# Comparing looked-up row numbers in PSUM in a recommendation kernel, with its useless matmuls moved

## The diff under test

Three of the four looked-up couples (0, 1 and 2) are compared straight from the PSUM tile that TensorE wrote; the copy to SBUF stays for couple 4 alone. The useless matmuls ahead of the spreading become two instead of five, and two more stand right behind the spreading. TensorE's waits for the copies shrink to one ahead of the second item, which overwrites the row numbers of couple 4.

```diff
-WARM_UP, SPACED_FROM, SPACER = 5, 3, 200
+WARM_UP, WARM_KEEP, SPACED_FROM, SPACER = 2, 2, 3, 200
+COMPARED_IN_PSUM = 3
...
-        looked_ids = sb("looked_ids_sb", [P, NL, WIDE])
+        looked_ids = sb("looked_ids_sb", [P, NL - COMPARED_IN_PSUM, WIDE])
...
-            for n in range(NL):
+            for n in range(COMPARED_IN_PSUM, NL):
                 act.wait_ge(ids_spread, n + 1)
-                act.copy(looked_ids[:, n, :], T[:, WIDE * n:WIDE * (n + 1)]).then_inc(ids_ready, 1)
+                act.copy(looked_ids[:, n - COMPARED_IN_PSUM, :], T[:, WIDE * n:WIDE * (n + 1)]).then_inc(ids_ready, 1)
...
-                dve.wait_ge(ids_ready, n + 1)
+                if n < COMPARED_IN_PSUM:
+                    dve.wait_ge(ids_spread, n + 1)
+                    ids = T[:, WIDE * n:WIDE * (n + 1)]
+                else:
+                    dve.wait_ge(ids_ready, n - COMPARED_IN_PSUM + 1)
+                    ids = looked_ids[:, n - COMPARED_IN_PSUM, :]
                 for t in range(SLICES):
                     i = SLICES * n + t
                     if i >= ONEHOTS:
                         dve.wait_ge(onehot_used, i - ONEHOTS + 1)
-                    dve.tensor_scalar(onehot[:, i % ONEHOTS, :], looked_ids[:, n, :],
+                    dve.tensor_scalar(onehot[:, i % ONEHOTS, :], ids,
                                       row_of[:, t:t + 1], None, ALU.is_equal).then_inc(onehot_made, 1)
...
+            for _ in range(WARM_KEEP):
+                pe.matmul(turn[:, 0:B], zeros[:, 0:P], zeros, start=True, stop=True)
             for n in range(NI):
                 for F in turn_before.get(n, ()):
                     turn_couple(F)
-                if n < 2:
-                    pe.wait_ge(ids_ready, min(2 * n + 2, NL))
+                if n == 1:
+                    pe.wait_ge(ids_ready, NL - COMPARED_IN_PSUM)
                 bilinear(n)
```

## What the kernel has to compute

```python
e = jnp.stack([tbl_f[ids[:, f]] for f in range(40)], axis=1)      # 2048 x 40 x 64
z = jnp.einsum('bie,fie,bif->bi', e[:, row], param, e[:, col])     # 780 pairs row < col
h = jnp.concatenate([z, dense_ctx], axis=1)                        # 2048 x 796
h = jnp.maximum(h @ W_top1 + b_top1, 0.0)                          # 512
h = jnp.maximum(h @ W_top2 + b_top2, 0.0)                          # 256
y = h @ W_top3
```

## The kernel as it stood

| | |
|---|---|
| median of 3 runs | 209.56 us (209.24 to 214.73) |
| profiled execution, its own time | 209.23 us |
| its span, slowest core | 207.7 us (cores: 206.7 to 207.7) |
| TensorE (PE) busy | 196.4 us, 95% |
| VectorE (DVE) busy | 134.5 us, 65% |
| ScalarE (ACT) busy | 44.9 us, 22% |
| GpSimd (POOL) busy | 95.1 us, 46% |
| granted TensorE clock, 6.5 to 8.2 us | 1.00 |
| granted TensorE clock, 8.2 to 9.2, 9.2 to 10.2, 10.2 to 11.2 us | 0.55, 0.50, 0.50 |
| granted TensorE clock, 11.2 to 12.2 us, 12.2 to 13.4 us | 0.74, 1.00 |

### One profiled run, no edit

The page is one execution under the profiler, slowest core; times in us unless marked ns, Lnnn a source line. Parts: engine busy times, 40 slices in busy tenths (PEclk is TensorE's granted clock), DMA queues, the critical chain, the costliest instruction groups (busy, mean ns, idle before and its releaser), DMA issues.

```text
span 207.7 us, 4160 instructions; the slowest of 8 cores (206.7 to 207.7 us)
## 1 busy us (share of the span) xinstructions
PE 196.4 (95%) x1470; PEld 119.5 (58%) x1470; DVE 134.5 (65%) x139; ACT 44.9 (22%) x119; POOL 95.1 (46%) x130
## 2 busy tenths in 40 slices
PE   6699799999988989999999999999999998999995
PEld 5375446466463652755646376463756655648682
DVE  1798698769495592794939679296794949630000
ACT  3315627333033030403030033100304000010032
POOL 3898888888888888888881000000000000000000
PEclk9789999999999999999999999999999999999999
DMA  5999914447995143251433324040000000000000
GB/s 94 258 273 357 319 47 126 120 120 201 284 279 144 59 129 116 32 200 33 122 124 107 104 84 125 0 126 3 0 3 0 0 0 5 0 0 3 0 0 0
DMA packets 9102, 20.75 MB, mean 100 GB/s; under 512 B 2301, under 2 KB 2574, under 8 KB 9082
## 3 DMA queue, kind: packets, MB, share of 16 engines
q1 hardware_dynamic: 6570, 18.19, 27.9%
q0 software_dynamic: 2048, 2.10, 5.8%
q10 hardware_dynamic: 464, 0.19, 0.6%
HBM read 20.48 MB, written 0.00 MB: 99 GB/s over the span
## 4 chain that ended last, share of the span: by engine, by line
PE 77%; DVE 9%; issue 9%; DMA 2%; SPq 1%; DVEq 1%; ACT 0%; ACTq 0%
PE T L480 37%; PE z L500 21%; DVE prod L422 9%; PE turn L450 7%; PE turn L511 3%; PE T L511 2%; DMA looked_tables<-tbl 2%; PE turn L460 2%; PE T L497 2%; PE z L450 2%; PE T L550 2%; SPq L291 1%; PE T L556 0%; PE turn L514 0%; PE T L514 0%
## 5 line engine op out<-in xcount | busy, mean ns | idle before, releaser
L422 DVE TENSOR_TENSOR prod<-T,p 128x1024 f32<-128x1024 f32 x95 | 110.3, 1217 | 44.8 <-PE T L480 31.5
L480 PE MATMUL T<-pT,w 64*128 64x256 f32 x780 | 103.0, 392 | 3.1 <-DVE prod L422 1.9
L480 PEld LDWEIGHTS T<-pT,w 64*128 64x128 f32 x780 | 74.4, 186 | 29.8 <-issue 25.8
L332 POOL DMA_INDIRECT stage<-tbl,idx x64 | 61.7, 964 | 12.9 <-POOL spacer L342 9.0
L500 PE MATMUL z<-prod,consts_sb 128*32 128x512 f32 x380 | 47.1, 595 | 0.0
L342 POOL TENSOR_TENSOR spacer<-spacer 128x200 f32<-128x200 f32 x61 | 32.8, 537 | 1.1
L364 ACT COPY pT<-turn 128x256 f32<-128x256 f32 x17 | 6.3, 372 | 102.2 <-PE turn L460 74.7
L500 PEld LDWEIGHTS z<-prod,consts_sb 128*32 128x32 f32 x380 | 12.1, 109 | 28.1 <-issue 28.1
L370 ACT COPY p<-turn 32x256 f32<-32x256 f32 x68 | 24.7, 363 | 0.8
L405 DVE TENSOR_SCALAR onehot<-looked_ids_sb,row_of_sb 128x512 f32<-128x512 f32 x32 | 18.2, 641 | 3.2 <-issue 3.2
L450 PE MATMUL turn<-onehot,looked_tables 125*64 125x256 f32 x96 | 14.1, 428 | 2.5 <-issue 1.6
(11 more groups left out here) (37 smaller groups left out, 47.2 us busy)
## 6 DMA issues: line engine op xcount, KB each, us to landing
w<-param SPq DMA_DIRECT2D x25, 512.0 KB, 3.8
looked_tables<-tbl SPq DMA_DIRECT2D x8, 224.0 KB
w_sb<-w SPq DMA_DIRECT2D x7, 256.0 KB
stage<-tbl,idx POOLq DMA_INDIRECT x64
w<-param SPq DMA_DIRECT2D x2, 256.0 KB
w_sb<-w SPq DMA_DIRECT2D x1, 512.0 KB
looked_tables<-tbl SPq DMA_DIRECT2D x8, 26.0 KB
w<-param SPq DMA_DIRECT2D x1, 128.0 KB, 3.3
```

The lines of the kernel that those rows point to most:

```text
L332: pool.indirect_dma_start(out=stage[:, n % STAGES, c, x, :], out_offset=None, in_=tables[f][:, :], in_offset=bass.IndirectOffsetOnAxis(ap= ...
L422: dve.tensor_tensor(to, sums, ps, ALU.mult).then_inc(prod_ready, 1)
L480: mm = pe.matmul(T[:, ring(n) + WIDE * t + B * h:ring(n) + WIDE * t + B * (h + 1)], w[rows, n % W_ITEMS, P * h:P * (h + 1)], values, start ...
```

## A guess before measuring

The prediction took VectorE's compares to bound the first 21 us; -0.69 us for the earlier start and +0.9 us for reading PSUM gave +0.2 us, carried to the end by a busy TensorE: 209.7 us, range 208.7 to 210.7.

## Timing with the edit

New time over old: 1.0126, so slower.

| | before | changed |
|---|---|---|
| median time, all executions | 209.77 us (209.24 to 214.73, 4 executions) | 212.20 us (211.49 to 213.06, 4 executions) |
| median without the 214.73 us | 209.56 us (209.24 to 209.98) | 212.20 us |
| ratio | | 1.0126, 95% interval 1.0074 to 1.0178 |
| profiled execution: time, slowest span | 209.23, 207.7 us | 211.49, 209.9 us |
| TensorE / VectorE / ScalarE / GpSimd busy | 196.4 / 134.5 / 44.9 / 95.1 us | 198.6 / 137.3 / 43.4 / 94.4 us |

The change made the kernel slower by about 2.6 us. In some executions a few cores ran at a lower granted clock and took several per cent longer, as in the 214.73 us of before; such executions are left out of the ratios and of the times given from here on, so that the 209.65 us of one expectation stands here as 209.61.

A forecast was written before the change was run, and what follows sets the result against it.

The forecast's parts named there:

- VectorE sets the pace: First 21 us: VectorE's 24 compares, one in 0.563 us, set the pace; TensorE needs 0.46 us each and catches up.
- Start of the compares: Ahead of the first compare: without the copy, compares begin at 6.02 us instead of 6.71, a gain of 0.69 us.
- The compare from PSUM: VectorE's 24 compares: reading PSUM takes 0.60 us each instead of 0.563, adding 24 x 0.037 = 0.9 us.
- The way in which it might have gone faster: VectorE's compares from PSUM at 0.563 us or less, escaping short-long alternation beside GpSimd; 0.69 us stays, time about 208.8 us.
- Carried to the end: From the start to the kernel's end: the net +0.2 us persists because TensorE is busy 95% of the span.
- The useless matmuls: TensorE's start: they matter less; three leave a workless stretch before 5.5 us, two fill 6.57 to 8.2 us awaiting tables.
- a clock that holds: TensorE's clock, at half from 8.2 to 11.8 us, may hold with the moved matmuls; TensorE has slack against VectorE there.

## Looking back

### Why the prediction was wrong

**The measured outcome and its cause.** The kernel went from 209.56 to 212.20 us (ratio 1.0126, interval 1.0074 to 1.0178) because VectorE's 24 compares read PSUM instead of SBUF. With the copies made and waited for, and only the compare's operand moved to PSUM, the kernel took 212.09 us (ratio to the kernel before 1.0130, interval 1.0071 to 1.0190); with the copy read, 209.61 us. Moving the useless matmuls alone changed nothing that could be measured: that last run has a ratio of 1.0014 (0.9996 to 1.0033). The loss has two parts. On every core a compare takes 0.66 us instead of 0.56, and on the cores 1 and 3 TensorE's signals that a comparison result has been used, or a couple is finished, reach the other engines up to 3.9 us after its rows end. The second sets the time: core 1 ended at 209.9 us, six other cores at 207.7 to 207.9.

**VectorE sets the pace: right.** The prediction read that the compares, and not TensorE, set the start of the pair products. On cores without late signals that held: the compares end at 21.84 us on core 0 and the pair matmuls start at 22.58.

**Start of the compares: about right.** It forecast that, without the copy to wait for, they start at 6.02 instead of 6.71 us; it was 6.04 on core 1 and 5.83 on core 0.

**The compare from PSUM: mis-sized.** The prediction took 0.60 us, from a product's 0.62 less a guess for the missing second tensor, and charged 24 x 0.037 = 0.9 us. A compare took 0.66 to 0.67 us, so the term is 24 times 0.10, or 2.4 to 2.5 us. Against a gain of 0.9 us on core 0 that makes 1.6 us (the compares end at 21.84 us instead of the 20.22 of core 1 before), not 0.2. The guess had no row behind it: the second tensor of the product does not show as time, and the product's 0.683 us is even less than the compare's 0.741. The way in which it might have gone faster, that a compare from PSUM escapes the alternation of short and long ones, came the other way round: the alternation went, and all were long.

**Carried to the end: wrong in the other direction.** Because TensorE is busy 95% of the time, the prediction carried every delay to the end. From the first pair matmuls to the end core 1 of before needed 186.8 us and core 0 of the changed kernel 185.2, since a core that starts early waits for gathered rows (1.14 us at 63.26 us before, 1.46 us at 57.78 us with the copies back). The cores without late signals therefore end at 207.7 to 207.9 us, 0.2 us at most behind the slowest core of before. Carried whole, the 1.6 us alone would have left the stated range (209.5 + 1.6 = 211.1, above 210.7); with the late spans taken away, the 0.2 us of these cores would have made it about 209.7 (209.5 + 0.2, an estimate), which is inside. That these two errors would have cancelled so far is luck and no merit of the sum.

**What was missed, and the step that failed.** The prediction priced the reading of PSUM as the compare's own duration alone, and put at nothing what it does to the hand-overs from TensorE. It has no term for the cores 1 and 3, where free places in the ring of comparison results and finished couples are signalled late. On core 1 VectorE stood still for 1.06 us and ScalarE took the first couple 3.87 us after TensorE's rows for it; the pair matmuls start at 24.46 us, and 24.46 + 185.4 = 209.9 us is the slowest span. Slower compares made in another way, with two tensors in SBUF at 0.79 us each, cost every core alike and made none late; so this is no consequence of pace. By what mechanism the reading makes the signals late stays open. The trace of before held a hint: there ScalarE's first copy of a couple came 1.3, 1.2 and 1.9 us after TensorE's rows on cores 0, 1 and 3, with compares that read SBUF, and 0.1 us after on cores 4 to 7. I had looked at one core.

**The useless matmuls: right that they matter little.** The prediction hoped for a clock that holds. In fact TensorE had not reached its full pace: the spreading took 1.86 us instead of 1.03, and the first couple 5.79 us instead of 4.30 on core 0 (where the next took 3.62), though 4.77 instead of 5.36 on core 1. The profile shows a granted clock of 1.00 there, so the rows' durations tell the pace and that column doesn't. TensorE's slack against the compares covered it, as the 209.61 us of the moved matmuls alone show.

### What to carry to other kernels

A copy out of PSUM that costs one operation can pay for itself when many operations read it afterwards: here 8 compares read each copy, and each took 0.1 us more from PSUM, which ate the start that was won. Size such a term from an operation with the same operands in the same place, and look at every core's spans and hand-overs, since the slowest core sets the time. A delay at the start counts only as far as later waits, here those for gathered rows, do not absorb it.

### What the runs showed of the hardware

- A float32 compare of 128 x 512 against one scalar a partition took 0.47 or 0.73 us from SBUF, in turns beside GpSimd's work, and 0.74 us from PSUM each time. The same compare with two tensors in SBUF came every 0.79 us on average, and GpSimd's gathers came every 2.45 us beside it, where they came every 1.72 us beside compares of one tensor in SBUF and every 1.66 us beside compares from PSUM.
- On cores 0 to 3, with compares that read PSUM, what TensorE signals arrived up to 5.1 us after the rows of its matmuls end; with all compares in SBUF and the same useless matmuls (two ahead, two behind) the lag was 0.1 us on all eight cores. With compares in SBUF and five useless matmuls ahead it was up to 1.9 us. Cores 4 to 7 showed no lag in any profiled execution.
- The lag outlasts the reading: with one couple in PSUM, over at 11.4 us, VectorE on core 3 still waited 1.38 us up to 13.60 us, and ScalarE until 18.28.
